# Two-layer kernel on Trainium2: the second layer begins after two turned quads, not eight, and the first group's order of work is changed

### What is the reference?

```python
def layer0(x, session_ids, channel_counts, seq_lens, W_sess, b_sess, W2, b2):
    xm = x * cmask[:, :, None]                                # x: 32 samples x 128 x 2048
    h = einsum('bct,bch->bht', xm, W_sess[session_ids]) + b_sess[session_ids][:, :, None]
    out = einsum('bht,hs->bst', gelu(h), W2) + b2[None, :, None]
    return out * tmask[:, None, :]

def layer1(x, language_ids, W, Wr, A, B):
    base = einsum('btd,od->bto', x, W)                        # 2048 x 2048 weights
    logits = einsum('btd,ed->bte', x, Wr) + 5.0 * one_hot(language_ids)
    gates = softmax over the top two of 8 logits, placed back among the 8
    h = einsum('btd,erd->bter', x, A)
    return base + 2.0 * einsum('bter,bte,eor->bto', h, gates, B)

x = x + layer0(x, ...)
x = x + layer1(x, ...)
```

### What does the change do?

The second layer begins once quads 0 and 1 are turned (four have passed the first layer); the quads of samples 0 and 1 alternate, and their x comes in 512-column pieces. The other four quads of these samples, and all of samples 2 and 3, go between the first group's tiles (12 quads at 4.6 tiles each, then 16 at 5.4). The first group's first four stages are reordered, so that its tiles need the columns in the order in which they are turned. Up to quad 45 a first-layer quad uses three banks (`spare_ps` for its output), so that both hidden halves are computed at once; turning goes through `layer0_ps[0]` and is copied by ScalarE. In the first group VectorE, not ScalarE, casts the second half of the activation. In every group the first tile of a low-rank stage moves ahead of the last pair of the stage before it. On VectorE the rests of the activation and the mask come ahead of the rests of the weights, in every group. The side weights (`side`) are split in four parts. Sample 2's x is held at first in the accumulator's c21 area.

```diff
 FIRST_STAGES = [
-    ("A11", "B", B11, SIDE0, True), ("A12", "B", B21, SIDE1, False),
-    ("A11", "B", B12, None, True), ("A12", "B", B22, None, False), "L12", "L11",
+    ("A11", "B", B11, SIDE0, True), ("A11", "B", B12, None, True), ("A12", "B", B21, SIDE1, True),
+    ("A12", "B", B22, None, True), "L12", "L11",
...
+    def low_rank(at, j):
+        half, source, first, starts = LOW_RANK[stages[at]]
+        out.append(("gated", half, source, first + j, 0, j, None, starts, at))
...
                 for k in (2 * pair, 2 * pair + 1):
-                    out.append((left, None, source, quarter, k, j, side, starts and k == 0, k == KH - 1))
+                    out.append((left, None, source, quarter, k, j, side, starts and k == 0, at))
+                if pair == KPAIRS - 1 and at + 1 < len(stages) and isinstance(stages[at + 1], str):
+                    low_rank(at + 1, j)
...
-FIRST_QUAD_STEPS = [4, 10, 15, 20, 25, 31, 37, 42, 48, 53, 59, 65, 71, 76, 82, 87, 93, 99, 107, 112, 117, 122, 127, 133]
-QUAD_STEPS = [9, 15, 25, 31, 41, 47, 57, 63, 69, 75, 81, 87, 93, 99, 111, 117]
+START_QUADS = 4
+FIRST_QUAD_STEPS = [int(4.6 * i) - 1 for i in range(12)] + [int(50 + 5.4 * i) for i in range(1, 17)]
+QUAD_STEPS = [9, 15, 25, 31, 41, 47, 57, 63, 69, 76, 82, 88, 93, 99, 112, 118]
+LAST_TURNED = 2 * QUADS + 12
+LAST_SPARE = 2 * QUADS + 14
...
+        def halves_at(g, n, offset):
+
+            return ([(group, q, h) for group, q in quads_at(g, n, offset) for h in range(HALVES)
+                     if h == 0 or has_spare(group, q)]
+                    + [(group, q, 1) for group, q in quads_at(g, n, offset + 2) if not has_spare(group, q)])
...
+        def layer0_bank(g, q, use):
+
+            if has_spare(g, q):
+                return [*layer0_ps, spare_ps][use]
+            return layer0_ps[(q + use) % 2]
...
+        def place_of(g, q):
+
+            return (q % 2, q // 2) if known(g, 0) and q < FIRST_QUADS else (q // CHUNKS, q % CHUNKS)
...
 # ScalarE, body
-                    for h in range(HALVES):
-                        for group, q in quads_at(g, n, 2 + 2 * h):
-                            gelu(group, q, h, layer0_bank(q, h))
+                    for group, q, h in halves_at(g, n, 2):
+                        gelu(group, q, h, layer0_bank(group, q, h))
+                        if h == 0 or not known(g, 0):
                             act_heads(group, q, h)
-                    for group, q in pe_turns_at(g, n, 15):
-                        copy_turned(group, q)
...
 # VectorE, body
+                    for group, q, h in halves_at(g, n, 3):
+                        if known(g, 0) and h == 1:
+                            act_head(group, q, 1)
+                        act_rests(group, q, h)
+                    for group, q in quads_at(g, n, 8):
+                        mask(group, q)
+                    for to in splits_at(g, n):
                         right_rests(*to)
...
-                    for h in range(HALVES):
-                        for group, q in quads_at(g, n, 3 + 2 * h):
-                            act_rests(group, q, h)
-                    for group, q in quads_at(g, n, 8):
-                        mask(group, q)
...
 # TensorE, body and start
                     for group, q in quads_at(g, n, 6):
-                        layer0_out(group, q, layer0_bank(q, 2))
-                    for h in range(HALVES):
-                        for group, q in quads_at(g, n, 2 * h):
-                            hidden(group, q, h, layer0_bank(q, h))
-                    for group, q in pe_turns_at(g, n, 13):
-                        turn_quad(group, q)
+                        layer0_out(group, q, layer0_bank(group, q, 2))
+                    for group, q in pe_turns_at(g, n, 0):
+                        turn_quad(group, q, layer0_ps[0])
+                    for group, q, h in halves_at(g, n, 0):
+                        hidden(group, q, h, layer0_bank(group, q, h))
...
-            for q in range(FIRST_QUADS + 3):
-                if q < FIRST_QUADS:
-                    for h in range(HALVES):
-                        hidden(0, q, h, layer0_ps[h])
+            for q in range(START_QUADS):
+                for h in range(HALVES):
+                    hidden(0, q, h, layer0_ps[h])
                 if q == 1:
                     pe.wait_ge(w2_ready, 1)
-                if 0 < q <= FIRST_QUADS:
+                if q > 0:
                     layer0_out(0, q - 1, spare_ps)
-                if q >= 3:
-                    first_turn(q - 3)
-            pe.wait_ge(first_copied, FIRST_QUADS)
+            turn_quad(0, 0, main_ps[0])
+            turn_quad(0, 1, main_ps[1])
+            layer0_out(0, START_QUADS - 1, spare_ps)
+            for h in range(HALVES):
+                hidden(0, START_QUADS, h, layer0_ps[h])
+            turn_quad(0, 2, main_ps[2])
             body(0)
             body(1)
```

More of the change, by code:

```diff
@@ L75, in tiles_of @@
     out = []
-    for stage in stages:
+    def low_rank(at, j):
+        half, source, first, starts = LOW_RANK[stages[at]]
+        out.append(("gated", half, source, first + j, 0, j, None, starts, at))
+    for at, stage in enumerate(stages):
         if isinstance(stage, str):
-            half, source, first, starts = LOW_RANK[stage]
-            out += [("gated", half, source, first + j, 0, j, None, starts, True) for j in range(2)]
+            if isinstance(stages[at - 1], str):
+                for j in range(2):
+                    low_rank(at, j)
             continue
@@ L196, in build @@
         channels_loaded = sem("channels_loaded")
-        first_loaded = sem("first_loaded")
+        first_loaded = [sem(f"first_loaded{i}") for i in range(START_QUADS)]
         ids_loaded = sem("ids_loaded")
@@ L334, in ends, with side_ends, last_tile_of, last_tile_of_slice @@
             return FIRST_ENDS if known(g, 0) else ENDS
[L336 to L340, removed]
+        def side_ends(g):
+            return FIRST_SIDE_ENDS if known(g, 0) else SIDE_ENDS
+        def last_tile_of(g, stage, j):
+            return max(n for n, entry in enumerate(tiles(g)) if entry[8] == stage and entry[5] == j)
+        def last_tile_of_slice(g, m):
+            starts = [start for _, _, start in slices(g)] + [n_tiles(g)]
+            return max(n for n in range(starts[m], starts[m + 1]) if tiles(g)[n][0] != "gated")
         def ends_before(g, engine):
@@ L382, in quads_at, with has_spare @@
             return out_
-        def turned_by_pe(g, q):
-            return isinstance(g, int) and (g < 2 or (g == 2 and QUADS * g + q < LAST_TURNED))
-        def pe_turns_at(g, n, offset):
-            return [(group, q) for group, q in quads_at(g, n, offset)
-                    if (known(g, 0) or known(g, 1)) and turned_by_pe(group, q)]
-        def ve_turns_at(g, n):
[L393 to L397, removed]
+        def has_spare(g, q):
+            return isinstance(g, int) and QUADS * g + q < LAST_SPARE
@@ new lines, in halves_at @@
+        def halves_at(g, n, offset):
+            return ([(group, q, h) for group, q in quads_at(g, n, offset) for h in range(HALVES)
+                     if h == 0 or has_spare(group, q)]
+                    + [(group, q, 1) for group, q in quads_at(g, n, offset + 2) if not has_spare(group, q)])
+        def pe_turns_at(g, n, offset):
+            if not (known(g, 0) or known(g, 1)):
+                return []
+            base = 0 if known(g, 0) else N_FIRST
+            return [(q // QUADS, q % QUADS) for q in range(START_QUADS - 1, LAST_TURNED)
+                    if pe_turning_step(q) + offset - base == n]
@@ new lines, in ve_turns_at @@
+        def ve_turns_at(g, n):
+            out_ = []
+            if not (known(g, 0) or known(g, 1)):
+                out_ += [(g, q, i) for q in range(1, QUADS, 2) for i, step in enumerate(turning_steps(q))
+                         if step - N == n]
+            if not known(g, 0) and not is_last(g):
+                out_ += [(g + 1, q, i) for q in range(1, QUADS, 2) for i, step in enumerate(turning_steps(q))
+                         if step == n and not (known(g, 1) and 2 * QUADS + q < LAST_TURNED)]
@@ L398, in ve_turns_at @@
             return out_
         def rows_free_at(g, n):
+            out_ = []
             if known(g, 0) or known(g, 1):
[L403 to L406, removed]
+                out_ += [(group, q) for group, q in pe_turns_at(g, n, 3 + SP_AHEAD) if q % CHUNKS == CHUNKS - 1
+                         and QUADS * group + q > 2 * CHUNKS + 3]
+            else:
+                out_ += [(g, q) for q in range(CHUNKS - 1, QUADS, CHUNKS)
+                         if turning_steps(q)[-1] + 1 + SP_AHEAD - N == n]
@@ L407, in rows_free_at, with splits_at @@
+            if not known(g, 0) and not is_last(g):
                 out_ += [(g + 1, q) for q in range(CHUNKS - 1, QUADS, CHUNKS)
-                         if turning_steps(q)[-1] + 1 + SP_AHEAD == n]
-            return out_
-        def layer0_bank(q, use):
```

(96 more changed lines are left out.)

237 lines of the change are left out of this document (128 added, 109 removed).

### What did one profiled run look like?

The page is one execution under the profiler, slowest core; times in us unless marked ns, Lnnn a source line. Parts: engine busy times, 40 slices in busy tenths (PEclk is TensorE's granted clock), DMA queues, the critical chain, the costliest instruction groups (busy, mean ns, idle before and its releaser), DMA issues. The chain is left out here.

```text
span 1978.6 us, 29323 instructions
## 1 busy us (share of the span) xinstructions
PE 1888.8 (95%) x8696; PEld 1545.9 (78%) x8696; DVE 1561.8 (79%) x2554; ACT 1038.2 (52%) x1805; POOL 670.2 (34%) x455
## 2 busy tenths in 40 slices
PE   6898899999999999999999999999999999999998
PEld 4776677877878888878888788878888788887887
DVE  7898898768676887888788797888878888887434
ACT  5565566656665456444564455544555445643331
POOL 4665665243221532226131352215322261223100
PEclk8899999999999999999999999999999999999999
DMA  3666877778798776786777777867767867768877
GB/s 137 242 227 236 287 267 245 250 267 283 259 306 292 248 254 209 254 275 203 257 248 242 260 215 243 268 229 247 248 203 263 277 212 249 233 235 272 271 264 257
DMA packets 173817, 491.55 MB, mean 248 GB/s; under 512 B 19794, under 2 KB 24018, under 8 KB 165330
## 3 DMA queue, kind: packets, MB, share of 16 engines
q1 hardware_dynamic: 173650, 489.52, 74.2%
HBM read 407.13 MB, written 82.31 MB: 247 GB/s over the span
## 5 line engine op out<-in xcount | busy, mean ns | idle before, releaser
L901 DVE TENSOR_TENSOR right<-raw,right 128x512 fp32r<-128x512 f32 x616 | 516.6, 844 | 319.4 <-ACT right L801 316.5
L1152 PE MATMUL main_ps<-right,left 128*128 128x512 f32 x1824 | 735.5, 403 | 17.3 <-DVE acc L983 11.5
L1154 PE MATMUL main_ps<-right,left 128*128 128x512 f32 x1824 | 717.1, 393 | 0.0
L1153 PE MATMUL main_ps<-right,left 128*128 128x512 f32 x1824 | 715.7, 392 | 0.0
L801 ACT CAST right<-raw 128x512 fp32r<-128x512 f32 x616 | 379.6, 620 | 509.6 <-PE main_ps L1154 308.7
L652 POOL TENSOR_TENSOR x_lo<-rows,x_hi 128x512 fp32r<-128x512 f32 x128 | 179.7, 1404 | 728.8 <-ACT x_hi L762 728.8
L1152 PEld LDWEIGHTS main_ps<-right,left 128*128 128x128 f32 x1824 | 344.8, 189 | 86.9 <-DVE acc L983 14.1
L1154 PEld LDWEIGHTS main_ps<-right,left 128*128 128x128 f32 x1824 | 344.4, 189 | 76.6
L1153 PEld LDWEIGHTS main_ps<-right,left 128*128 128x128 f32 x1824 | 345.9, 190 | 63.3
L657 POOL TENSOR_TENSOR rows<-rows,masked 128x512 f32<-128x512 f32 x128 | 195.0, 1523 | 366.4 <-DVE masked L936 366.4
L966 DVE STREAM_TRANSPOSE x1t<-rows 32x256 f32<-32x256 f32 x656 | 285.8, 436 | 10.6
(11 more groups left out here) (96 smaller groups left out, 2172.6 us busy)
## 6 DMA issues: line engine op xcount, KB each, us to landing
right<-right_kept SPq DMA_DIRECT2D x360, 512.0 KB, 5.0
raw<-w SPq DMA_DIRECT2D x320, 256.0 KB, 4.0
raw<-right_sums SPq DMA_DIRECT2D x256, 256.0 KB, 4.5
out<-acc SPq DMA_DIRECT2D x64, 512.0 KB, 7.9
rows<-x SPq DMA_DIRECT2D x31, 1024.0 KB, 7.3
right_kept<-right SPq DMA_DIRECT2D x60, 512.0 KB, 4.4
sums<-w SPq DMA_DIRECT2D x16, 1024.0 KB, 6.1
right_sums<-sums SPq DMA_DIRECT2D x16, 1024.0 KB, 5.5
```

The costliest lines, as they stand in the source:

```text
L901: return nc.vector.tensor_tensor(out_, whole, head.bitcast(F32), ALU.subtract)
L1152: nc.tensor.matmul(out_, left_hi, right_hi, start=start, stop=False, skip_group_check=resumed)
L1153: nc.tensor.matmul(out_, left_hi, right_lo, start=False, stop=False, skip_group_check=resumed)
L1154: return nc.tensor.matmul(out_, left_lo, right_hi, start=False, stop=stop, skip_group_check=resumed)
```

### How fast was the old version?

| | |
|---|---|
| median of 3 runs | 1981.01 us (1978.58 to 1983.89) |
| the profiled execution, its time / its span | 1980.44 us / 1978.6 us |
| TensorE (PE) busy | 1888.8 us, 95%, 8696 matmuls |
| VectorE (DVE) busy | 1561.8 us, 79% |
| ScalarE (ACT) busy | 1038.2 us, 52% |
| GpSimd (POOL) busy | 670.2 us, 34% |
| mean granted TensorE clock | 0.986 |
| HBM traffic | 247 GB/s over the span |

### Did it help?

The edit cost 1.5% of the run time.

| | before | after |
|---|---|---|
| median | 1980.79 us | 2010.19 us (2009.27 to 2012.58, 4 runs) |
| ratio after / before | | 1.0153, 95% interval 1.014 to 1.0165 |
| profiled execution, time / span | 1980.44 / 1978.6 us | 2012.58 / 2010.6 us |

What follows compares the result with a forecast made beforehand. The prediction took TensorE to bound the kernel's steady part, busy 509 of 520 us, with the change acting on losses ahead of that. Its terms, 13 + 15 + 5 - 8 = 25 us saved, gave 1956 us, range 1938 to 1974.

Steps and rivals of the forecast that it cites:

- The early start: Kernel start, 40 to 60 us: beginning the second layer after four quads, not eight, takes back 13 us.
- 15 of the 39.1 us of waiting for the activation's rests: First-layer products waiting for VectorE's act_lo: rests made three tiles ahead should remove about 15 of 39.1 us.
- Moving the low-rank tiles: Waits for acc: the first bank's eviction gets three tiles instead of one, saving 5 of 19.0 us.
- VectorE's extra load: First group: added casts, rests and masks on VectorE make TensorE wait for weights, charged at 8 us.
- The strongest way to a loss: First group: VectorE becomes its limit, all 25 us are lost, about 1985 us; slower by over 0.3% had chance 0.06.

### Why was the prediction wrong?

The forecast was 1956 us, 25 us faster than the 1981 us of the kernel before; it came out at 2010 us, 30 us slower.

**The main cause is the bank that turning shares with the first layer.** To have three first-layer banks the change gave the spare bank to the output product and sent the turned quads through `layer0_ps[0]`, which the next quad's first product needs. TensorE then waits for ScalarE's copy out of that bank, 35.9 us in 16 waits, and before turning for the gelu that reads it, 11.9 us. With the banks alone put back (two alternating first-layer banks, turning through the spare bank) the kernel took 1986.4 us, ratio 1.0027 instead of 1.0153: 25 of the 30 us. With only the copy made one tile earlier and ahead of the weights' heads it took 1998.1 us; the wait for the copy fell from 31.1 to 3.2 us in the first group, while turning waited 17.5 us for the gelu instead of 9.4. The Trainium skill's page "Perfetto Trace Analysis", section "Matmuls", says that independent matmul groups should rotate through different PSUM banks, so that emptying one overlaps the products of the next. This trace agrees: where the turned quad and the next first product shared one bank, TensorE stood still for 7.55 us between them and the copy did not overlap with its work.

**The second cause is VectorE's load in the first group**, of which the forecast had a price, 8 us. With the casts of the activation's second half given back to ScalarE alone the kernel took 2003.0 us, ratio 1.0114 instead of 1.0153, 8 us less, with intervals that overlap; given back together with the banks they were worth 12 us (ratio 0.9968 against 1.0027). That kernel, with banks and casts both put back, took 1975.6 us, 0.3% faster than before; so the rest of the change is a small gain. The Trainium skill's page "Perfetto Trace Analysis", section "Optimizing Scalar/DVE Operations", says that where VectorE is saturated some of its work may well go to ScalarE. The change went the other way, and the trace agrees with the page: with two banks, VectorE was busy for 309.1 of 343.6 us of the first group with the casts and for 285.6 of 339.2 us without, and ScalarE, which took them, for 214.5.

Step by step:

- *The early start gives back 13 us.* Right in kind. The second layer began at 39.0 us instead of 58.8, 19.8 us earlier; less some 10.6 us of products moved into the first group, 9 us.
- *15 of the 39.1 us of waiting for the activation's rests go.* This is the step that failed. The wait did go, all of it, but it was read as time that comes free. The code that removed it added a wait of the first product for the copy of a turned quad, and that wait alone is 35.9 us, with 11.9 us more before the turning. It stands in the diff (turning through `layer0_ps[0]`, the copy two tiles after the turning), and was put at nothing: a quad turned after tile 11 is copied in ScalarE's work for tile 13, and the next quad's product on that bank stands right behind tile 12.
- *Moving the low-rank tiles saves 5 of the 19.0 us of waiting for evictions.* The waits put down to evictions fell from 17.5 to 5.5 us in the third and later groups, but those groups take 1339.6 us instead of 1339.9. 12.7 us of idle time stand there in three pieces at the borders of groups, where evictions had been the releaser before, now with none that the profile shows, and the stretches at half clock are 17.1 us instead of 3.4. Nothing was won.
- *VectorE's extra load costs 8 us.* The casts alone measured 8 and 12 us. Not in the sum were the eight more additions into the accumulator in the first group, 14 instead of 6 at 0.68 us, which the new order of the stages brings: TensorE waits 8.1 us for evictions there, where it waited for none. No run took them out.
- *The strongest way to a loss was said to be VectorE as the limit of the first group, 1985 us.* The first group did take the loss, 32 us net, but with VectorE busy for 306.4 of 364.6 us, a smaller share than the 309.1 of 343.6 us of the faster kernel with two banks. More than its load it was the shared bank, at which TensorE stood until ScalarE had copied.

VectorE's new order is no cause by itself; what it does depends on the banks. Its old order put back alone gave 10 us: ScalarE's wait for the identity that VectorE adds to the next weights fell from 73.1 to 55.4 us in the first group, and TensorE's wait for the copy behind it from 35.9 to 26.3 us. Put back together with the banks it cost 15 us (ratio 1.0102 against 1.0027), as TensorE then waited 28.9 us for the activation's rests in the first group instead of 9.9. And with two banks ScalarE's wait for the identity was mostly slack: with the identity moved forward it fell from 60.5 to 38.2 us, and the kernel took 1986.2 us (ratio 1.0009 against 1.0027, with intervals that overlap).

Two things are open. Why the first group with banks and casts put back still takes 339.2 us, 7 more than the 332.3 that 321.7 and the moved products make, was not isolated. In its trace TensorE stands still once, ahead of the last low-rank tile of the group's first half, for an addition into the accumulator by VectorE that was a copy by ScalarE before the stages were reordered; the kernel before waits for no eviction in this group:

```profile
PE main_ps L1242 <- DVE acc L1070: 4.7, 1, 4.7
```

The quads also come at 4.6 tiles each at first, not 5.4. And no run undid the low-rank tiles or the order of the stages alone.

### What carries over to other kernels?

A wait that a change removes is only a gain if what it puts in its place is priced as well: for each buffer that gets a second use, write down who empties it, at which place of that engine's queue, and whether the next writer stands before or after. Here freeing one bank by sending another user through a bank already in rotation cost 25 us, as the engine that empties it had other work queued ahead. Undo parts in pairs: here the order of VectorE's work changed its sign with the banks, 10 us won alone and 15 us lost with two banks. And a long wait in one engine's list is not yet a price: cutting one of 60.5 us to 38.2 us changed nothing that these runs can tell apart.

### What did the runs show of the hardware?

At the borders of the later groups the granted clock fell after the longer stops of TensorE and mostly not after the shorter ones. In the kernel before a stop of 2.3 us (at 861 us) went with a lower clock, and stops of 2.6, 2.3 and 2.5 us (the one at 1327 us is shown) did not:

```profile
858.00:868.00 10.00, 7.52 (x26) 5.42 (x25) 7.60 (x13) 2.45 (x4) 1.27 (x1) 0.83 0.61 192
1326.00:1336.00 10.00, 7.69 (x38) 6.17 (x37) 5.61 (x10) 2.96 (x5) 1.28 (x1) 1.00 0.73 238
```

In the kernel after stops of 4.0, 3.1, 4.3 and 4.3 us all did; the first and the third:

```profile
891.00:901.00 10.00, 5.95 (x15) 4.52 (x15) 4.35 (x8) 3.65 (x6) 1.27 (x1) 0.68 0.59 190
1357.00:1367.00 10.00, 5.74 (x21) 4.66 (x21) 5.61 (x9) 4.04 (x7) 1.27 (x1) 0.83 0.65 214
```

Together that is 17.1 us at half clock (1.2 GHz instead of 2.4) against 3.4 us. So shorter waits inside these groups bought nothing: the stop at the border of two groups grew. What made it longer, no run isolated. In the stretch around 50 us, too, the clock is 0.66, with the stop of 7.55 us. The length of a stop does not settle it alone: in the kernel before the clock is 0.83 from 140 to 160 us, where the longest stop is 2.2 us.
